# Graph network kernel: the one-hot matrices of the gather passes built by four tensor-scalar comparisons

### What is the reference?

```python
# layer 0, called twice; edge_index = [src, dst]
msg = h[src]
summed = jax.ops.segment_sum(msg, dst, num_segments=n_nodes)
cnt = jax.ops.segment_sum(jnp.ones((src.shape[0],), h.dtype), dst, num_segments=n_nodes)
...
# layer 1, three times
messages = norm[:, None] * x[col]
return jax.ops.segment_sum(messages, row, num_segments=n)
```

### What was edited?

Each group's one-hots are made by four tensor_scalar comparisons of `iota16` (128x128 bf16) with one f32 place per partition, in place of one tensor_tensor comparison of 128x512. ScalarE writes the places of four groups (128x16) as f32 into one of four tiles, and VectorE waits for that tile once per four groups. The DVE loop is unrolled 16 times in place of 8. All of this is in `gather_pass`.

```diff
+        locf = [lay.take(4 * C) for _ in range(4)]
...
-        q_g = {n: sem("s_g_" + n) for n in ("ix", "oh", "mm", "sum", "add", "cnt")}
+        q_g = {n: sem("s_g_" + n) for n in ("ix", "lf", "oh", "mm", "sum", "add", "cnt")}
...
                         nc.scalar.copy(gidx[u][:], idx[o][:, bass.ds(t * 4, 4)]).then_inc(q["ix"], 1)
+                        if there(t - 4, QG):
+                            act.wait_ge(q["oh"], b0 + 4 * (t - 3))
+                        nc.scalar.copy(locf[u], loc[o][:, bass.ds(t * 4 * C, 4 * C)]).then_inc(q["lf"], 1)
...
-                    def one_hot(t, u):
+                    def one_hot(t, u, turn):
+                        if u % 4 == 0:
+                            dve.wait_ge(q["lf"], i0 + turn * 4 + u // 4 + 1)
                         if there(t - 4, NG):
                             dve.wait_ge(q["mm"], b0 + t - 3)
-                        near = loc[o][:, bass.ds(t * C, C)].unsqueeze(2).to_broadcast([P, C, P])
-                        nc.vector.tensor_tensor(S[u % 4].rearrange("p (g n) -> p g n", g=C), near16, near,
-                                                ALU.is_equal).then_inc(q["oh"], 1)
+                        for j in range(C):
+                            k = (u % 4) * C + j
+                            last = nc.vector.tensor_scalar(S[u % 4][:, j * P:(j + 1) * P], iota16[:, :],
+                                                           locf[u // 4][:, k:k + 1], None, ALU.is_equal)
+                        last.then_inc(q["oh"], 1)
...
-                        if u == 0:
+                        if u % 8 == 0:
                             blk[0] = block_of(mybir.EngineType.DVE, o, t, 8)
...
-                            one_hot(t + 3, (u + 3) % 4)
+                            one_hot(t + 3, (u + 3) % 16, turn + (u + 3) // 16)
...
-                        one_hot(k, k)
+                        one_hot(k, k, 0)
...
-                    schedule(dve, NG, 8, 3, 0, step)
+                    schedule(dve, NG, 16, 3, 0, step)
```

More of the change, by code:

```diff
@@ L1023, in step @@
                             need(dve, q["cnt"], t)
-                            a = acc[:, bass.ds(blk[0][u], 1), D:D + 1]
+                            a = acc[:, bass.ds(blk[0][u % 8], 1), D:D + 1]
                             nc.vector.tensor_tensor(a, a, ps[4 + u % 4][:, W3:W3 + 1].unsqueeze(1), ALU.add
```

### What does the profiler show before the change?

One profiled execution on the slowest core, in us unless ns is written; L12 is line 12 of the kernel. 1 busy time (PEld: TensorE's weight loads), 2 busy tenths in 40 slices (PEclk: granted clock), 3 DMA queues, 4 the chain that ended last, 5 costly groups with the idle time before them and its releaser, 6 DMA issues. The chain is left out here.

```text
span 18518.7 us, 356423 instructions
## 1 busy us (share of the span) xinstructions
PE 12688.6 (69%) x82800; PEld 9456.1 (51%) x82801; DVE 11912.0 (64%) x45266; ACT 6613.2 (36%) x15217; POOL 6423.6 (35%) x6481
## 2 busy tenths in 40 slices
PE   2666664357567447546545645888878888699998
PEld 2555554234543334333333334867768677566665
DVE  6766665456866765677776676888878888622222
ACT  0122220044036016205304402766657666333333
POOL 0566666701721730570471273233322333100000
PEclk9655555566578566657757756999989999799999
DMA  4000002376554546554454444733337333211111
GB/s 179 18 23 23 23 23 83 120 253 235 152 127 174 140 116 256 178 135 147 157 139 138 164 138 110 245 100 93 93 95 245 102 93 93 54 50 50 50 50 45
DMA packets 1294195, 2178.15 MB, mean 118 GB/s; under 512 B 170128, under 2 KB 944976, under 8 KB 1293520
## 3 DMA queue, kind: packets, MB, share of 16 engines
q1 hardware_dynamic: 999888, 1423.12, 22.7%
q0 software_dynamic: 293888, 751.22, 16.5%
HBM read 1193.57 MB, written 980.15 MB: 117 GB/s over the span
## 5 line engine op out<-in xcount | busy, mean ns | idle before, releaser
L990 POOL DMA_INDIRECT work<-msg,gidx x2720 | 2947.1, 1084 | 4631.4 <-ACT gidx L982 3841.3
L1052 PE MATMUL ps<-work,za 128*128 128x192 bf16 x10880 | 1851.1, 350 | 2065.8 <-issue 801.7
L940 DVE TENSOR_SCALAR work<-ps,iota_p 128x512 bf16<-128x512 f32 x2720 | 1997.4, 749 | 1166.8 <-PE ps L890 1148.7
L1052 PEld LDWEIGHTS ps<-work,za 128*128 128x128 bf16 x10880 | 1312.7, 133 | 2447.6 <-issue 1321.0
L950 ACT CAST work<-ps 128x768 bf16<-128x768 f32 x2720 | 2116.7, 800 | 1220.8 <-PE ps L927 1194.2
L927 PE MATMUL ps<-za,work 128*128 x10880 | 1767.1, 300 | 673.0 <-DVE work L940 639.0
L927 PEld LDWEIGHTS ps<-za,work 128*128 128x128 bf16 x10880 | 1023.4, 115 | 1726.2 <-issue 1683.4
L555 POOL DMA_INDIRECT rec_a<-work x1568 | 1578.7, 1007 | 825.5 <-DVE work L446 438.3
L1300 POOL DMA_INDIRECT work<-msg,gidx x1088 | 1028.6, 945 | 2115.5 <-ACT gidx L1310 1847.9
L1020 DVE TENSOR_REDUCE work<-ps 128x64 f32<-128x192 f32 x2720 | 954.2, 351 | 1032.1 <-PE ps L1052 895.5
L1592 DVE TENSOR_TENSOR za<-iota,loc_b 128x512 f32<-128x512 bf16 x544 | 376.4, 692 | 1767.6 <-PE ps L1675 1767.1
(11 more groups left out here) (263 smaller groups left out, 25146.4 us busy)
## 6 DMA issues: line engine op xcount, KB each, us to landing
msg<-work SPq DMA_DIRECT2D x1360, 384.0 KB, 2.4
work<-oh_kept_b SPq DMA_DIRECT2D x408, 512.0 KB, 4.0
msg<-work SPq DMA_DIRECT2D x544, 264.0 KB, 2.9
za<-oh_kept_a SPq DMA_DIRECT2D x272, 512.0 KB, 3.9
oh_kept_a<-work SPq DMA_DIRECT2D x272, 256.0 KB, 2.5
oh_kept_b<-work SPq DMA_DIRECT2D x272, 256.0 KB, 2.5
work<-msg,gidx POOLq DMA_INDIRECT x3808
rec_a<-nodes SPq DMA_DIRECT2D x68, 576.0 KB, 16.4
```

Of the source, the lines that this page charges most:

```text
L940: nc.vector.tensor_scalar(oht(u), ps[u % 2], iota_p[:], None, ALU.is_equal).then_inc(q["oht"], 1)
L990: pool.indirect_dma_start(M[u][:, k * C * W3:(k + 1) * C * W3], None, msg3[:, :], bass.IndirectOffsetOnAxis(gidx[u][:, k:k + 1], 0)).then_ ...
L1052: last = nc.tensor.matmul(ps[4 + u % 4][:, 0:W3], S[u % 4][:, j * P:(j + 1) * P], m[:, j * W3:(j + 1) * W3], start=(j == 0), stop=(j == C ...
```

### How fast was the old version?

| what | value |
|---|---|
| median time | 18528.95 us |
| profiled execution, its time | 18520.48 us |
| its span | 18518.7 us |
| granted TensorE clock, mean | 0.741 |
| busy in the span: PE / DVE / ACT / POOL | 69% / 64% / 36% / 35% |
| one-hots of the gather passes (L1005), 2720 | 681 ns median |
| indirect gathers (L990), 2720 | 947 ns median, 1084 ns mean, 7033 ns longest |
| last gather pass, first one-hot to last addition | 10480.08 to 11275.48 us |

### What did the forecast say?

GpSimd's indirect gathers, lengthened by VectorE's one-hots, were taken to bound the gather passes. Savings of 240 us in four later passes and 20 us in the first, 260 from 18529, gave 18270 us, range 18070 to 18620.

### What happened to the run time?

New time over old: 0.9832, so faster.

The changed kernel takes 18214.99 us (median of 4 runs, 18204.11 to 18226.22); the kernel before, on the same chip, 18526.21 us. The ratio is 0.9832, 95% interval 0.9816 to 0.9847: 311 us less. The profiled execution took 18205.87 us, with a span of 18204.1 us.

What follows compares the result with a forecast made beforehand.

Steps and rivals of the forecast that it cites:

- GpSimd, not VectorE, limits the gather passes: Last gather pass: GpSimd's gathers (550.3 us) and gaps (151.4) fill the 700 us window, so shortening the one-hot alone brings nothing.
- One hold of 0.68 us replaced by four short ones: Gather passes: one-hot comparison holds GpSimd's gathers at their start; four short holds with gaps should shorten the wait.
- a gather should then wait 0.05 us or so in place of 0.16: Gather passes: average wait per gather (1.107 less 0.947) falls, saving 0.11 us a group.
- The later four passes were forecast to lose 240 us in all: Four later gather passes: 0.11 us saved on each of 4 x 544 = 2176 groups, 240 us.
- the first pass, "held by VectorE and TensorE", at 20 us: First gather pass, which also counts: limited by VectorE and TensorE, so given a gain of only 20 us.
- Four issue in about 0.5 us, no longer than now: VectorE's four comparisons a group: about 0.5 us together, bounded by a trace row of 213 ns for 128 x 100 f32.
- The prediction's weaker way to lose the gain: VectorE in gather passes: each comparison costs a full 0.21 us, 1.2 us a group, and the gain shrinks to near nothing.
- a wait in the middle of a gather: Strongest counter-case: each comparison may hold GpSimd, or be held, mid-gather; 0.1 us more per group over 2720 groups, 18800 us.

### Why was the prediction right, and the steps that were not?

The forecast was 18270 us, and the kernel takes 18215. It was right about who waits for whom and about the size; two of its reasons were not: the new comparisons are not short holds but hardly hold a gather at all, and the first pass is limited by GpSimd too.

**GpSimd, not VectorE, limits the gather passes: right.** After the change, in the last 680 us before the last gather of the last pass ends, GpSimd's gathers take 510.0 us and its gaps 170.7. With nearly all of the comparison work left out the five passes sum to 3595.3 us, against 3614.7 with it, so VectorE's time is not what was saved. On the contrary, a group now takes VectorE 1.051 us, where it waits for nothing, against 1.002 before.

**The main cause: gathers no longer wait for a long comparison that reads two SBUF operands.** Before, 999 of the 2720 gathers had such a comparison running 0.1 us after their start, and took 1304 ns on average; those with VectorE idle took 946. The 381 gathers that began 0.1 to 0.4 us into a comparison ended 0.82 us after it did, within a few nanoseconds. After, 1055 gathers meet a comparison there, and take 948. The proof is the kernel before with its iota operand read from PSUM, as f32 in place of bf16: the same single comparison of 681 ns, gathers of 947 ns in the last pass, and 18213.04 us, which is all of the gain. That the operand became f32 is not the reason, for an f32 addition of 6.82 us with both operands in SBUF still held the gather under it for 7.52 us there. With ScalarE's copies and the unrolling alone the kernel took 18562.68 us against 18535.74 for the kernel before beside it, so nothing came from them.

The Trainium skill, "SBUF — State Buffer", section "Who interferes with whom", says that a VectorE instruction with two SBUF inputs contends with a GpSimd instruction that reads SBUF. The traces agree, 1304 ns against 946, and the run with one operand in PSUM confirms it.

**One hold of 0.68 us replaced by four short ones, so that "a gather should then wait 0.05 us or so in place of 0.16": too cautious, because they are hardly holds.** The mean of all gathers fell from 1084 to 964 ns, and in the 700 us of the last pass from 1107 to 953, so 0.006 us of waiting was left there above the median of 0.947. The later four passes were forecast to lose 240 us in all; they lost 288.8 (3172.6 to 2883.8). What the forecast described is what four comparisons that still read two SBUF operands do: with those the four later passes lost 221 us and the kernel took 18337.59 us. A good part of what waits are left after the change stands at the addition to the accumulator, which still reads two SBUF operands: 239 gathers had it running 0.1 us after their start and took 1055 ns. With the iota operand in PSUM 252 gathers met the same addition there and took 950 ns, so the addition alone does not explain it; why it holds them behind the tensor_scalars stays open.

**The term that was wrong: the first pass, "held by VectorE and TensorE", at 20 us.** It lost 10.4 us (741.3 to 730.9), but for another reason. GpSimd filled it too, before: 542.0 us of gathers and 177.4 us of gaps out of 741.3, and 21 us behind the last gather. Its gathers were held up less, 996 ns on average against 1094 to 1113 in the later passes, so there was less to win; with the iota operand in PSUM, where they took 948, the pass took 724.4 us.

**"Four issue in about 0.5 us, no longer than now": wrong, and harmless.** The row that it was taken from, 213 ns for 128x100 f32, shows one size alone and no distance between two starts. The four start 0.162 us apart, and from the first to the addition behind them 0.65 us pass where there were 0.60. VectorE had the room: it idled 194.2 of 700 us before the change. The prediction's weaker way to lose the gain, VectorE needing 1.2 us a group, was met by the four comparisons with two SBUF operands: 1.21 us a group, and still 198 us less, since that is still below the 1.31 us that a gather with its gap took in that kernel.

**What was feared, a wait in the middle of a gather, does exist, but VectorE pays for it.** The forecast feared that the new comparisons would hold GpSimd, or be held by it, in the middle of a gather. Mean length of a comparison, by when in a gather it begins:

| comparison, 128x128 bf16 | 0 to 0.45 us | 0.45 to 0.70 us | 0.70 to 1.25 us |
|---|---|---|---|
| tensor_scalar (after the change) | 246 ns | 394 ns | 260 ns |
| tensor_tensor cut in four | 291 ns | 284 ns | 286 ns |

So a tensor_scalar that falls in a certain quarter of a microsecond of the gather is longer, as if it waited for GpSimd, and the tensor_tensor is not. The gathers that meet it at their start are not longer for it (948 ns), and since GpSimd is the limit it costs the passes at most the few microseconds by which the kernel with the operand in PSUM is below in them (3607.0 against 3614.7 us).

**Length of the hold.** Four tensor_tensors in place of one, both operands still in SBUF, gave 18337.59 us, 198 us of the gain: shorter holds help, no hold helps more. That run also takes VectorE 1.21 us a group, so whether what it lacks of the full gain is all due to holds is not shown.

### What carries over to other kernels?

Where GpSimd issues indirect gathers back to back and sets the pace, look at the spread of its instructions and not only at their median: two lengths (here 0.95 and, beside the comparisons, up to 1.64 us) that go with what VectorE runs at their start mean a wait that no row calls one, for it is inside the busy time. Here it paid to leave the VectorE operation beside them one SBUF operand, by moving a constant to PSUM or the places to a per-partition scalar, even though the latter made VectorE itself slower; it had the room, with 1.05 us a group against GpSimd's 1.27. One SBUF operand is no guarantee: the f32 copy of 128x6400 has only one, took 3.62 us, and held the gather under it for 3.82 us, so the operation in question has to be tried. And an engine's idle time put down to another, TensorE's 1068.7 us for the comparisons here, is no price as long as a third engine fills the window.

### What did the runs show of the hardware that was not expected?

- There are two kinds of wait. A gather waits near its start for a tensor_tensor with two SBUF operands (1304 against 946 ns). A one-operand bf16 tensor_scalar that begins 0.45 to 0.70 us after a gather's start is longer (394 against 246 ns), where the tensor_tensor of the same size is not (284 against 291 ns).
- A tensor_tensor comparison with one operand as f32 in PSUM takes exactly as long as with both as bf16 in SBUF: 681 ns for 128x512.
- The mean granted TensorE clock of the kernel before was 0.74 in four of the 13 executions beside the experiments and 0.83 in the other nine, and their median times are the same (18535.5 and 18535.7 us). The profiled executions of the kernel before (0.741) and of the changed kernel with the single comparison put back (0.828) show where the two differ: mostly in the first fifth of the span, which is ahead of the gather passes.

The row of the granted clock in 40 slices, of the kernel before and of the kernel with the comparison put back:

```profile
PEclk9655555566578566657757756999989999799999
PEclk9999999976577556657657756999989999799999
```
